# Moving dense products and count transposes within the count stage of a graph kernel

### Which function is being tuned?

```python
adj = jnp.zeros((n, n), dtype=x.dtype)
adj = adj.at[edge_index[0], edge_index[1]].set(1.0)
adj = adj.at[edge_index[1], edge_index[0]].set(1.0)
adj = adj + jnp.eye(n, dtype=x.dtype)
deg = jnp.sum(adj, axis=1)
dinv = 1.0 / jnp.sqrt(deg)
adj = adj * dinv[:, None] * dinv[None, :]
return adj @ (x @ weight) + bias
```

### Which lines change?

The four products of node tile 0 are issued ahead of the groups, behind a wait for `lohi_ready`. Group w then holds a product of tile 1 + w // 4 in place of tile w // 4, so that tiles 1 to 4 are done inside the groups. The turns of count tiles 0 to 4 are issued one to a group in groups 11 to 15, in place of two to a group in groups 12 to 14 and one in group 15. The turns of tiles 5, 6 and 7 stand behind every third of the first nine of the last twelve products (tiles 5 to 7). ScalarE's copies of h are put in a matching order: that of tile 0 stands between the steps of `hot_lo`.

```diff
                 pe.nop().then_inc(slots_free, G)
                 pe.wait_ge(w_in, 32)
+                pe.wait_ge(lohi_ready, 1)
+                for c in range(DC):
+                    weigh(0, c)
                 pe.wait_ge(consts, 2)
                 pe.wait_ge(table_ready, 1)
...
-                    weigh(w // DC, w % DC)
                     if w >= 12:
-                        for t in ((0, 1), (2, 3), (4, 5), (6,))[w - 12]:
-                            pe.wait_ge(window_taken, 2 * t + 2)
-                            turn_count(t)
-
-                for c in range(DC):
-                    pe.wait_ge(h_ready, 1)
-                    weigh(4, c)
-                pe.wait_ge(window_taken, NW)
-                turn_count(TT - 1)
-                for m in range(5, TT):
+                        pe.wait_ge(h_ready, 1)
+                    weigh(1 + w // DC, w % DC)
+                    if w >= 11:
+                        pe.wait_ge(window_taken, 2 * (w - 11) + 2)
+                        turn_count(w - 11)
+
+                for i in range(3 * DC):
+                    m = 5 + i // DC
                     pe.wait_ge(h_ready, m - 3)
-                    for c in range(DC):
-                        weigh(m, c)
+                    weigh(m, i % DC)
+                    if i % 3 == 2 and i < 9:
+                        t = 5 + i // 3
+                        pe.wait_ge(window_taken, 2 * t + 2)
+                        turn_count(t)
...
-                for k in range(4, EC // LB):
-                    low_hots(k)
-
...
-                for m in range(3):
-                    take_h(m)
-                for t in range(TT - 1):
+                for k in range(4, EC // LB):
+                    if k == 10:
+                        take_h(0)
+                    low_hots(k)
+                take_h(1)
+                take_h(2)
+                for t in range(TT):
                     take_sign(t)
-                for m in range(3, 5):
-                    take_h(m)
-                take_sign(TT - 1)
-                for m in range(5, TT):
-                    take_h(m)
+                    if t in (0, 4, 5, 6):
+                        take_h(max(3, t))
+                take_h(TT - 1)
```

### Where does the old version spend its time?

One profiled execution on the slowest core, in us unless ns is written; L12 is line 12 of the kernel. 1 busy time (PEld: TensorE's weight loads), 2 busy tenths in 40 slices (PEclk: granted clock), 3 DMA queues, 4 the chain that ended last, 5 costly groups with the idle time before them and its releaser, 6 DMA issues. The chain is left out here.

```text
span 1192.1 us, 18236 instructions
## 1 busy us (share of the span) xinstructions
PE 995.1 (83%) x5424; PEld 773.8 (65%) x5425; DVE 630.6 (53%) x1500; ACT 480.3 (40%) x921; POOL 195.2 (16%) x255
## 2 busy tenths in 40 slices
PE   2787973989999898999077988989997999874898
PEld 1334551878888787888065866867885888662664
DVE  7784845666666666665374553333233324226535
ACT  6964501653545554453042233233332323222543
POOL 3000000212332222222000013102301320230100
PEclk9898987899999999999678998999998999896999
DMA  3002039785769798593311244345433542245221
GB/s 119 1 2 121 21 109 321 252 285 170 205 229 298 260 312 297 162 304 67 89 36 40 85 159 141 81 133 141 99 96 124 127 95 89 53 105 217 69 92 53
DMA packets 73653, 168.66 MB, mean 141 GB/s; under 512 B 7856, under 2 KB 8256, under 8 KB 73088
## 3 DMA queue, kind: packets, MB, share of 16 engines
q1 hardware_dynamic: 61040, 134.19, 33.1%
q0 software_dynamic: 12560, 33.80, 12.2%
HBM read 137.99 MB, written 29.98 MB: 141 GB/s over the span
## 5 line engine op out<-in xcount | busy, mean ns | idle before, releaser
L1038 PEld LDWEIGHTS ps_h<-rowsT,w_sb 128*128 128x128 f32 x1536 | 177.7, 194 | 3.5 <-issue 1.4
L1038 PE MATMUL ps_h<-rowsT,w_sb 128*128 128x128 f32 x1536 | 178.1, 277 | 1.0 <-ACT rowsT L1058 1.0
L117 PE MATMUL ps_y<-w_hl,hT_hl 128*128 128x512 f32 x576 | 147.5, 413 | 26.7 <-DVE hT_hl L1118 26.4
L117 PEld LDWEIGHTS ps_y<-w_hl,hT_hl 128*128 128x128 f32 x576 | 109.2, 195 | 59.9 <-DVE hT_hl L1118 35.4
L117 PE MATMUL ps_f<-w_hl,meanT 128*128 128x512 f32 x384 | 96.2, 401 | 2.5 <-DVEq L1724 2.5
L117 PE MATMUL ps_f<-w_hl,xnT 128*128 128x512 f32 x384 | 92.6, 390 | 0.0
L1082 ACT ACTIVATE hT<-ps_h,b1T 128x128 f32<-128x128 f32 x192 | 54.4, 365 | 86.0 <-PE ps_h L1038 85.9
L1099 DVE TENSOR_TENSOR w_hl<-w_sb,w_hl 128x1024 fp32r<-128x1024 f32 x64 | 75.3, 1220 | 22.1 <-ACT w_hl L1064 22.1
L117 PEld LDWEIGHTS ps_f<-w_hl,meanT 128*128 128x128 f32 x384 | 74.2, 194 | 18.6 <-issue 2.9
L117 PEld LDWEIGHTS ps_f<-w_hl,xnT 128*128 128x128 f32 x384 | 72.4, 189 | 15.2
L1633 ACT ACTIVATE h<-h 128x512 f32<-128x512 f32 x32 | 20.2, 632 | 132.6 <-DVE h L1736 132.6
(11 more groups left out here) (379 smaller groups left out, 1560.5 us busy)
## 6 DMA issues: line engine op xcount, KB each, us to landing
w_sb<-in_L_ffn_w SPq DMA_DIRECT2D x16, 2048.0 KB, 9.8
w_sb<-in_L_ffn_w SPq DMA_DIRECT2D x32, 1024.0 KB, 10.6
h_dram<-h SPq DMA_DIRECT2D x32, 257.0 KB, 2.8
x<-in_L_gnn_Wl SPq DMA_DIRECT2D x8, 1024.0 KB, 5.4
x<-in_L_gnn_Wr SPq DMA_DIRECT2D x8, 1024.0 KB, 5.2
f_sb<-in_L_ffn_f SPq DMA_DIRECT2D x2, 4096.0 KB, 14.2
count_dram<-count_rows SPq DMA_DIRECT2D x8, 512.0 KB, 2.6
affine<-in_L_ffn_b SPq DMA_DIRECT2D x16, 256.0 KB, 5.3
```

The source lines that it names most:

```text
L117: ins = pe.matmul(ps, left(a, i), right(b, i), start=start and u == 0, stop=stop and u == len(terms) - 1, **kw)
L1038: ins = pe.matmul(ps_h[:, f, :], w1_sb[:, b, c, f * P:(f + 1) * P], rowsT[:, c, :], start=c == 0, stop=c == DC - 1)
```

### What were the times without the change?

| | before |
|---|---|
| median of 3 runs | 1200.52 us (1198.63 to 1204.18) |
| profiled execution, its own time | 1193.92 us |
| span of its profile | 1192.1 us |
| TensorE matmul busy | 995.1 us (83%) |
| VectorE busy | 630.6 us (53%) |
| ScalarE busy | 480.3 us (40%) |
| mean granted TensorE clock | 0.928 |

### What was predicted before the run?

The prediction took the second turns' waits for ScalarE, then VectorE's square root, as the bound. With 2 us lost at the start and groups 5.2 us apart, scaling moved from 130.83 to 122: about -8.8 us, 1191.8 us, range 1187 to 1198.

### What happened to the run time?

The edit saved 1.1% of the run time.

| | before | after |
|---|---|---|
| median of 4 runs | 1200.14 us (1198.63 to 1204.18) | 1188.47 us (1183.06 to 1192.57) |
| ratio after/before | | 0.989, 95% interval 0.9846 to 0.9933 |
| span of the profile | 1192.1 us | 1185.0 us |
| group 11 starts | 79.71 us | 79.95 us |
| scaling of h starts | 130.83 us | 117.42 us |

The change made the kernel faster, by 11.7 us in the medians and by 13.2 us (8 to 18) by the ratio. In the traces the scaling of h starts 13.4 us earlier, and so does the next stage.

The account below looks back on a forecast made before the run.

Parts of the forecast that it names:

- the delay at the start: Start of the count stage: tile 0's four products overrun TensorE's 2.42 us gap and hold up register loads, 1 to 3 us, likeliest 2.
- the distance between the late groups: Groups from 11 to 15: with one turn each, 1.98 and 1.06 us drop from 8.2, leaving 5.2 us per group.
- The second turn's wait is removed and the late visits run at full clock.: Late groups: the 1.98 us wait for ScalarE goes; group 15's ten visits take 2.48 us instead of 4.00.
- From group 15 the square root ends 19.5 us later, and it takes over from the products as the last release.: End of the stage: group 15 starts at 102.5 us, VectorE's square root ends near 122 and releases the scaling of h.
- The sum is -8.8 us, at 1191.8.: Whole kernel: scaling of h starts near 122 instead of 130.83 us, about -8.8 us, giving 1191.8 us.
- Everything behind shifts along.: Code behind the scaling of h: it moves earlier by the same sum, about 8.8 us.
- Half clock makes it slower, 1207 us.: Front products and spread turns at half clock: 5 us at the start, 2 in each of five groups; slower had chance 0.06.

### Why the direction was right and the size too small

The main cause of the gain is that TensorE no longer stands still for ScalarE between two turns. With two turns in a group the second waited 1.98 us, three times, until ScalarE had emptied the PSUM halves; with one turn per group and the last three spread between products, all 5.9 us are gone. With the new places of the turns alone, the stretch from group 11 to the scaling of h fell from 51.1 to 38.5 us, against 37.5 with the whole change, and the whole kernel ran at a ratio of 0.986 (0.981 to 0.990). The moved products alone left all three waits in place and gave 1.7 us in the trace; their ratio, 0.997 (0.995 to 1.000), is not clear of no gain. Whether they add to the time beside the turns is not shown.

The gain adds up in the traces. From group 11 to the last product TensorE needed 50.4 us before (79.71 to 130.10) and 35.2 after (79.95 to 115.13), 15.2 less. Its idle time fell by 8.2 us: 5.9 of ScalarE waits, 1.9 of issue gaps, the rest of waits for VectorE. Its busy time fell by 7.0 us: four products that moved to the front, 3.4 us; the visits of groups 14 and 15, which ran in part at the lower clock (3.72 and 4.00 us, now 2.48 and 2.52), 2.7 us; and 0.9 us that no single row shows. 1.6 us were given back, since the scaling now waits for VectorE's square root: it started 0.7 us after the last product before and 2.3 us after it now. That leaves 13.6 us.

Two terms of the predicted sum failed, the delay at the start and the distance between the late groups; that the second turns' waits go and that the square root then comes last was right. Point by point:

- *The second turn's wait is removed and the late visits run at full clock.* Right. The visits of group 15 (its ten matmuls of one-hot blocks) took 2.52 us instead of 4.00, at a granted clock of 1.00. With turns 5 to 7 put back to back in the otherwise changed kernel, the 2 us waits returned and the clock fell with them to 0.75 over these turns and 0.83 over the products behind them, for 8.8 us in all: 5.9 of waits, about 4.1 of turns and products slowed by the clock, less 1.6 because the square root no longer came last; 0.4 us are not assigned. So turns back to back cost more than their waits. Whether the idle time or the lack of other matmuls between the turns lowered the clock was not separated. The Trainium skill ("TensorE: Matmul & The Clock Gate", Part 1) says that activity releases the throttle; these traces agree, with 1.00 where the turns were spread and 0.75 to 0.85 behind turns that waited, though not yet behind the first of them (the visits after it took 2.48 us).
- *The four front products delay everything by 2 us.* This step failed: group 11 started 0.24 us later. It had been assumed that the register loads behind the products, which fetch the places of a group's blocks, wait for them. The extra visits (those ahead of the groups) in fact began as the products ended, 33.95 against 33.10 us before, with no gap behind the products. That the loads went on while the products ran is inferred from this, since register loads leave no record in the trace. The next ten visits also took 3.59 instead of 4.44 us, at a granted clock of 0.66 over that group instead of 0.53. These early times differ between executions: in the four other kernels with the products in front the ten visits took 2.75 us and group 11 started at 78.86 to 79.53 us, in the two kernels without them 4.44 and 3.71 us and 79.71 and 80.15 us. So the products in front cost at most 0.24 us by group 11 in any of these traces, where 2 us had been charged. The Trainium skill ("TensorE: Matmul & The Clock Gate", "Architectural detail") gives TensorE a queue of 64 instructions from which weight loads can be pulled forward; the trace agrees for weight loads, the first of a turn running at 86.84 us under the product of 86.41 to 87.43 us. How long the queue is, no run shows.
- *Groups with one turn follow 5.2 us apart.* This step failed too, and it was the larger error: from group 11 to group 15 it took 18.0 us instead of 20.8, 4.5 for each group. The estimate kept the 0.89 us of idle time that stood behind a second turn, which had itself been held back. Behind a turn that need not wait the gap was between none and 0.49 us. With each turn held back until the product ahead of it had ended, the gaps were 0.52 to 0.67 us and the groups 5.1 us apart; with three waits less that had long been met, the four groups took 17.6 us, in one execution. So what TensorE's program waits for ahead of the gap bears on it, but what makes up the last 0.3 us and more of the 0.9 to 1.2 us is open.
- *From group 15 the square root ends 19.5 us later, and it takes over from the products as the last release.* Right: 97.95 to 117.34 us is 19.4.
- *The sum is -8.8 us, at 1191.8.* The scaling came at 117.42 instead of 122 us: 1.8 us from the start and 2.8 from the groups are the whole of the error. The median of 1188.47 lies in the range of 1187 to 1198; the ratio, applied to 1200.14, gives 1186.9, just below it.
- *Everything behind shifts along.* The next stage began 13.4 us earlier. The two profiled executions differ by only 7.1 us at their ends, but the code behind that point is the same in every kernel run here, and took 1026.2 us before, 1032.4 after, and between 1021.8 and 1035.8 us in the five experiments, in no order that follows the change. A pair of profiles can't show that part of the lead was lost there; the times, 8 to 18 us, agree with 13.4.
- *Half clock makes it slower, 1207 us.* It didn't happen: the four products in front ran at a granted clock of 1.00, and so did every stretch from group 11 to the last product. Only the group behind the front products was at 0.66, above the 0.53 of before.

### What carries over to other kernels?

When one engine fills a two-part buffer that a slower engine empties, give the fills to stretches with other work between them: two turns back to back cost a wait of 2 us each time, and the clock then fell to 0.75 to 0.85 and slowed the work behind them. A gap read behind an instruction that had waited must not be carried over to one that will not wait; take it from a place where the same sequence runs freely. Work put into an idle gap can be nearly free even when it overruns the gap: behind the four products the next work began 0.85 us later than before, and group 11 only 0.24 us later.

### What was not expected of the hardware?

- The cost of turns back to back through the clock: with turns 5 to 7 together, 5.9 us of waits came with 8.8 us of delay.
- Which late groups run slowly moves from kernel to kernel: 14 and 15 before, 13 and 14 with the products alone, though both have the same double turns. With one profile of each, whether this goes with the kernel or with the execution is open.
- A wait that is long met may not be free on TensorE: with three such waits left out, four groups took 17.6 instead of 18.0 us, in a single execution.
- The same code behind the graph stage took from 1021.8 to 1035.8 us over seven executions, a spread as large as the gain.
